# Memory attention: PSUM banks split 2 and 3 instead of 3 and 2 between score tiles and turned tiles

## The chip, the cores and the metric

The kernel runs on one core of one Trainium2 chip, as a single launch. The metric is the device time in microseconds; the lower the better. A core has four compute engines that run side by side, each with its own queue worked off in order: TensorE (PE in the profile; its weight loads are PEld), VectorE (DVE), ScalarE (ACT) and GpSimd (POOL). SyncE (SP) issues DMAs. PSUM is the memory that TensorE writes; this stage of the kernel uses it as 8 banks of 128 x 512 floats.

## The reference, cut to what matters

The program is two transformer layers of four parts (attention, routed FFN, memory attention, ternary FFN). The change lies in the third part, which for each of 2048 tokens and 8 heads repeats three times: scores against 256 memory rows, entmax-1.5 of the scores, weighted sum of the memory's values.

```python
Q = layernorm(hidden, g_state, b_state) @ Wq.T
K = (mn @ Wk.T).reshape(N, H, hd).transpose(1, 0, 2)
V = (mn @ Wv.T).reshape(N, H, hd).transpose(1, 0, 2)
xi = Q.reshape(B, S, H, hd).transpose(0, 2, 1, 3)
for _ in range(NUM_STEPS):                      # 3
    scores = jnp.einsum('bhsd,hnd->bhsn', xi, K) * beta
    w = entmax15(scores)                        # square(clip(x - tau, 0))
    xi = jnp.einsum('bhsn,hnd->bhsd', w, V)
out = xi.transpose(0, 2, 1, 3).reshape(B, S, H * hd) @ Wo.T
```

Its result is normalised and added to the residual.

## The kernel before, in words

All of this is in `memory_attention`. The matrices are folded ahead of it, so a step is one product: first-step scores are tokens times `K.M`, later ones are the weights of the step before times `K.G`, and the output is the last weights times `K.VO`.

**Units and periods.** A token tile (128 tokens, 16 of them) goes through 3 steps; a tile and a step together are a unit, 48 in all, in the order written out in `UNIT_TILES`. A unit has 8 heads in 4 pairs (b = 0 to 3); a pair fills one PSUM bank (128 x 512). The loop `for p in range(FIRST, END)` runs over periods, and each engine writes out its own part of period p. Unit i has its scores in period p = i, three rounds of threshold refinement in the periods after that, and its final weights, their transposition ("turning") and their squares in period i + 5 (`LAST` = 5). So in a period every engine works on units p to p - 5.

**TensorE in period p** (lines 1848 to 1866): scores of unit p for pairs 0, 1, 2 (`scores`, L1803, 8 matmul records a pair); where a new tile begins next, `turn` (L1836); half of up to 8 output products (`products`, L1827) or, where the period has none, 4 `idle_matmuls` (L1845, 8 records), which compute nothing that is used and write into a bank of the turned tiles; scores of pair 3; again idle matmuls where there are no products; the transposes of unit p - 5 for pairs 0 to 3 (`transposes`, L1815, 4 records a pair); the other half of the products. With the 8 products there are none of the idle ones, and the other way round.

**ScalarE in period p** (`parts`, `copies`, `squares`): 10 head-wise Relu of rounds 1 and 2 (L1886), copies of the score pairs 0 and 1 from PSUM to `Z` (L1874), 6 Relu of the last round, copy of pair 2, 5 Relu of round 0, the copy of a new tile's states where there is one (L1910), copy of pair 3, then the four squares of unit p - 5 (L1881), which read the turned pairs from PSUM and write the weights into `R`. After a tile's output: one scaling (L1921).

**GpSimd** does the Relu of the heads in `POOL_HEADS` (L1931, 11 a period) and small steps of the output's norm. **VectorE** does the statistics of each round (L1967), the 8 largest of each score row (L1960), and the short chains that end in the thresholds (L2000, L2033), for which both other engines' Relu wait.

**The banks.** PSUM holds `z_ps` (`SCORE_BANKS` banks), `T_ps` (`TURN_BANKS`), `y_ps` (2) and `h_ps` (1), 8 together. Pair b of unit i has the number n = 4 i + b and takes bank n modulo the count. The two waits in which the counts stand:

```python
if n >= SCORE_BANKS:
    pe.wait_ge(s_zc, n + 1 - SCORE_BANKS)    # L1796, scores: copies done
if n >= TURN_BANKS:
    pe.wait_ge(s_w, n + 1 - TURN_BANKS)      # L1810, transposes: squares done
```

`s_zc` counts ScalarE's copies of score pairs, `s_w` its squares. `idle_matmuls` has the second wait as well (L1843), with n = 4 i.

In periods 5 to 18, 35 to 42 and 45 TensorE has idle matmuls (23 periods; called idle periods below), in 19 to 34, 43, 44, 46 and 47 it has products (product periods). New tiles are turned in 9, 10, 20, 22, 23, 25, 27, 30, 31 and 34 of these, and before period 5 in each. After period 47 there are no scores, and the products come 16 a period.

Of the kernel before, what the change touches and what calls it, by code (L numbers as in the profile page):

```python
# [1686 lines left out]
def memory_attention(nc, K):  # L1687
# [11 lines left out]
    act_heads = lambda i, r: [h for h in range(H2) if h not in pool_heads(i, r)]  # L1699
    by_pool = lambda i, r: sum(len(pool_heads(j, r)) for j in range(i))  # L1700
    by_act = lambda i, r: sum(len(act_heads(j, r)) for j in range(i))
    SCORE_BANKS, TURN_BANKS = 3, 2
    LAST = NR + 2
    tile_of, step_of, unit_at, before = UNIT_TILES, [], {}, []
    for i, tile in enumerate(tile_of):
# [639 lines left out]
def sandwich(nc, w, out):  # L2345

    K = Shared()
    with ExitStack() as ctx:
        sb = lambda n, s, d=F32: ctx.enter_context(nc.sbuf_tensor(n, s, d))
        K.X, K.ident, K.ident_bf, K.mask = (sb("X", [P, NT, D]), sb("ident", [P, P]), sb("ident_bf", [P, P], BF16),  # L2350
                                            sb("mask", [P, P], BF16))
        K.mhalf = sb("mhalf", [P, NT])
        K.s_held = ctx.enter_context(nc.semaphore("s_held"))
        K.s_ternary = ctx.enter_context(nc.semaphore("s_ternary"))
        K.ternary = nc.dram_tensor("ternary", [P, 2, 2 * HC * P], F32, kind="Internal").ap()
        part = lambda prefix: {n[len(prefix):]: a for n, a in w.items() if n.startswith(prefix)}
        K.w_memory, K.w_ffn = part("L1_attn_"), part("L1_ffn_")
        with ExitStack() as stage:
            alloc_attention(nc, stage, K)
            K.w_proj_in = w["L0_attn_Wproj"]  # L2360
            attention_inputs(nc, K, w["L0_attn_Wqkv"], w["L0_attn_x"], [w["L0_attn_lambda_" + n] for n in ("q1", "k1", "q2", "k2")])
            attention_heads(nc, K)
            attention_output(nc, K)
        alloc_memory(nc, ctx, K)
        with ExitStack() as stage:
            alloc_routed(nc, stage, K)
            route(nc, K, part("L0_ffn_"))
            routed_ffn(nc, K)
            routed_output(nc, K)

        memory_attention(nc, K)
        ternary_ffn(nc, K, out)
# [26 lines left out]
```

## Time and profile before

| | |
|---|---|
| median of 3 runs | 1747.9 us (1746.5 to 1750.17) |
| the profiled execution, its own time | 1747.71 us |
| its span, first to last instruction | 1746.0 us |
| granted TensorE clock, mean over the span | 0.944 of full speed |
| memory attention in it | about 925 to 1610 us |
| periods 6 to 47 in it | 992 to 1545 us |

The span is 1.7 us shorter than the time of the same execution. Busy shares over the whole span mix four stages; the rows further down are those of the memory stage. In a row of the timeline the first number is the start in us from the span's start, the second the length of a run of like instructions, xN their count; brackets give the engine's idle time ahead of it and who ended that. On ScalarE consecutive instructions overlap by some 0.1 us, so the distance between two starts, not the length, is what one costs. A matmul group's length holds the drain of the last one.

### The profile page before, as it was taken

How to read it: one execution, taken by the hardware profiler on the slowest of the kernel's cores; microseconds unless marked ns; L12 is line 12 of the kernel's file. 1: busy time of each engine (PE TensorE's matmuls, PEld its weight loads, DVE VectorE, ACT ScalarE, POOL GpSimd, SP SyncE). 2: the span in 40 equal slices, each digit the busy share in tenths (PEclk: the TensorE clock that was granted, in tenths of full speed). 3: DMA queues.
4: the chain of work that ended last, by engine and by line, in shares of the span. 5: the costliest groups of instructions: out<-in, count | busy, mean ns of one | idle time of the engine just before them, and what ended most of it. 6: DMA issues, size and time to landing. Idle time of an engine off the chain costs nothing. (4 is left out here: it accounts for less than half of the span.)

```text
span 1746.0 us, 26940 instructions
## 1 busy us (share of the span) xinstructions
PE 1520.8 (87%) x8532; PEld 1024.7 (59%) x8532; DVE 1273.4 (73%) x3442; ACT 1092.4 (63%) x2352; POOL 1092.9 (63%) x1279
## 2 busy tenths in 40 slices
PE   7799999999999563688856899999999999987998
PEld 4333444334443142575645788888888888776565
DVE  5687888878886035734265999999999999973433
ACT  2146666666666510303124899999999999994332
POOL 7215665656657632033144899999999999974353
PEclk9789999999999866989987999999999999999899
DMA  5301010010100005712100000000000100000000
GB/s 193 109 23 35 21 36 21 23 36 20 36 22 2 1 0 202 259 70 97 49 0 1 1 1 1 1 1 1 1 1 1 49 1 1 1 1 1 0 25 25
DMA packets 39813, 59.85 MB, mean 34 GB/s; under 512 B 9132, under 2 KB 33592, under 8 KB 38776
## 3 DMA queue, kind: packets, MB, share of 16 engines
q1 hardware_dynamic: 39672, 58.13, 10.4%
q8 instruction: 69, 1.13, 0.3%
q14 instruction: 72, 0.59, 0.1%
HBM read 40.93 MB, written 16.78 MB: 33 GB/s over the span
## 5 line engine op out<-in xcount | busy, mean ns | idle before, releaser
L1931 POOL TENSOR_SCALAR c_R<-c_Z,c_negtau 128x256 f32<-128x256 f32 x519 | 588.5, 1164 | 51.2 <-DVE c_negtau L2000 29.1
L618 ACT ACTIVATE a_PT<-a_sc 128x512 f32<-128x512 f32 x576 | 317.7, 600 | 189.8 <-PE a_sc L686 185.0
L1886 ACT ACTIVATE c_R<-c_Z,c_negtau 128x256 f32<-128x256 f32 x1017 | 425.4, 515 | 3.2 <-DVE c_negtau L2000 1.6
L523 DVE TENSOR_REDUCE a_mpart<-a_nat 128x1 f32<-128x512 f32 (+3 forms) x640 | 364.0, 627 | 78.3 <-PE a_nat L653 41.2
L1967 DVE BATCH_NORM_STATS2 c_stat<-c_R 128x6 f32<-128x512 f32 x576 | 380.9, 678 | 2.1 <-ACT c_R L1886 2.0
L650 PE MATMUL a_nat<-KS,QS 96*128 96x512 bf16 (+3 forms) x768 | 242.6, 344 | 15.3 <-PEq L80 9.2
L1803 PE MATMUL c_z<-mem,c_R 128*128 128x256 f32 x1024 | 231.5, 379 | 0.0
L686 PE MATMUL a_sc<-QS,KS 128*128 128x512 bf16 (+3 forms) x768 | 220.2, 330 | 8.3 <-ACT a_PT L618 5.7
L490 POOL TENSOR_SCALAR_AFFINE_SELECT a_PT<-a_PT 128x512 f32<-128x512 f32 x128 | 79.0, 635 | 221.6 <-ACT a_PT L618 221.6
L1803 PEld LDWEIGHTS c_z<-mem,c_R 128*128 128x128 f32 x1024 | 193.1, 190 | 25.2
L1960 DVE MAX8 c_x<-c_Z 128x8 f32<-128x256 f32 x384 | 152.2, 408 | 26.2 <-ACT c_Z L1874 25.6
L686 PEld LDWEIGHTS a_sc<-QS,KS 128*128 128x128 bf16 x768 | 61.2, 97 | 179.5 <-ACT a_PT L618 148.6
L706 PE MATMUL a_OT<-a_PT,a_VH 128*32 128x512 f32 (+3 forms) x1536 | 153.7, 495 | 3.3 <-POOL a_PT L490 3.2
L1815 PE MATMUL c_T<-ident,c_R 128*128 128x128 f32 x768 | 106.7, 282 | 35.6 <-ACT c_R L1881 35.0
L1803 PE MATMUL c_z<-mem,c_hT 128*128 128x256 f32 x512 | 120.1, 389 | 8.7 <-ACT c_hT L1910 8.7
L650 PEld LDWEIGHTS a_nat<-KS,QS 96*128 96x128 bf16 x768 | 76.0, 99 | 79.1 <-DVE a_mpart L523 48.8
L1874 ACT ACTIVATE c_Z<-c_z 128x512 f32<-128x512 f32 x192 | 108.9, 584 | 20.9 <-PE c_z L1803 20.2
L1827 PE MATMUL c_y<-mem,c_R 128*128 128x256 f32 x512 | 121.7, 388 | 0.0
L1815 PEld LDWEIGHTS c_T<-ident,c_R 128*128 128x128 f32 x768 | 85.9, 142 | 56.4 <-ACT c_R L1881 46.4
L1881 ACT ACTIVATE c_R<-c_T 128x512 f32<-128x512 f32 x192 | 104.0, 594 | 22.5 <-PE c_T L1815 22.5
L1803 PEld LDWEIGHTS c_z<-mem,c_hT 128*128 128x128 f32 x512 | 99.2, 196 | 24.3 <-ACT c_hT L1910 9.2
L653 PE MATMUL a_nat<-mask,ident_bf 128*128 128x128 bf16 x512 | 106.4, 227 | 0.0
(319 smaller groups left out, 2233.5 us busy)
## 6 DMA issues: line engine op xcount, KB each, us to landing
qk_parts<-a_parts SPq DMA_DIRECT2D x16, 384.0 KB, 2.6
made<-m_made SPq DMA_DIRECT2D x24, 256.0 KB, 3.0
mem<-made SPq DMA_DIRECT2D x3, 2048.0 KB, 7.9
QS<-qk_parts SPq DMA_DIRECT2D x180, 32.0 KB
KS<-qk_parts SPq DMA_DIRECT2D x180, 32.0 KB
X<-in_L_attn_x_dram SPq DMA_DIRECT2D x4, 512.0 KB, 6.9
ternary<-a_W_T SPq DMA_DIRECT2D x1, 2048.0 KB, 6.3
mem<-in_L_ffn_wq_dram SPq DMA_DIRECT2D x1, 2048.0 KB, 14.4
```

Source lines behind the costliest of these rows:

```text
L523: dve.tensor_reduce(mpart[:, b, j:j + cnt, i, k0 // 512], src, AX.X, ALU.max).then_inc(s_max, 1)
L618: act.activation(PT[:, n % 3, c, :], sc[:, u % 2, :], ACT.Exp, scale=SCALE0).then_inc(s_exp, 1)
L650: ins = pe.matmul(out, QS[0:MROW, h.buf, j, q:q + P], KS[0:MROW, h.buf, j, b * T + k0:b * T + k0 + w], start=True, stop=diag >= w)
L686: ins = pe.matmul(sc[:, u % 2, col:col + w], KS[:, h.buf, j, b * T + kt * P:b * T + (kt + 1) * P], QS[:, h.buf, j, b * T + q0:b * T + q0 + ...
L706: ins = pe.matmul(OT[32 * c:32 * c + 32, q0:q0 + w], VH[:, h.buf, b * TB + kt, :], PT[:, n % 3, c, col:col + w], start=(kt == 0), stop=(kt ...
L1803: ins = pe.matmul(z_ps[:, n % SCORE_BANKS, e * NMEM:(e + 1) * NMEM], L, G[:, m, h, :], start=(m == 0), stop=(m == 1))
L1815: ins = pe.transpose(T_ps[:, n % TURN_BANKS, (2 * e + m) * P:(2 * e + m + 1) * P], whole(i, h)[:, m * P:(m + 1) * P], K.ident[:])
L1827: ins = pe.matmul(y_ps[:, k % 2, 0:D], weights(i, h, m), K.VO[:, m, h, :], start=(n == 0), stop=(n == 15))
L1886: act.activation(split(i, h) if r < NR else whole(i, h), Z[:, slot(i), h, :], ACT.Relu, bias=threshold(i, r, h)).then_inc(s_ra[r], 1)
L1931: pool.tensor_scalar(split(i, h) if r < NR else whole(i, h), Z[:, slot(i), h, :], threshold(i, r, h), 0.0, ALU.add, ALU.max).then_inc(s_rp ...
L1960: dve.max(x8[:, h, :], Z[:, slot(i), h, :]).then_inc(s_max, 1)
L1967: dve.bn_stats(stat[:, r, b, :], R[:, slot(i), b, :]).then_inc(s_stat, 1)
```

## The change

Two constants trade places: the score tiles take turns in two PSUM banks where they had three, and the turned tiles in three where they had two. The sum stays 8 banks. The wait of each kind of pair is then for the copy two pairs before instead of three, and for the square three pairs before instead of two. No instruction is added, removed or moved.

```diff
-    SCORE_BANKS, TURN_BANKS = 3, 2
+    SCORE_BANKS, TURN_BANKS = 2, 3
```

## Rows read from the trace of the kernel before

**Rows 1.** The page, part 1: busy us, share of the span, instructions.

```profile
PE 1520.8 (87%) x8532; PEld 1024.7 (59%) x8532; DVE 1273.4 (73%) x3442; ACT 1092.4 (63%) x2352; POOL 1092.9 (63%) x1279
```

**Rows 2.** Waits, 1000 to 1500 us: engine, line, who ended it, total us, times, longest.

```profile
PE c_T L1815 <- ACT c_R L1881: 24.5, 38, 2.0
ACT c_R L1881 <- PE c_T L1815: 11.7, 40, 1.4
```

**Rows 3.** Timeline, PE and ACT in idle period 12, 1069.9 to 1083.3 us.

```profile
1069.92 5.35 PE L1803 MATMUL c_z<-mem,c_R 128*128 128x256 f32 x24
1070.62 4.15 ACT L1886 ACTIVATE c_R<-c_Z,c_negtau 128x256 f32<-128x256 f32 x10
...
1074.66 1.06 ACT L1874 ACTIVATE c_Z<-c_z 128x512 f32<-128x512 f32 x2
...
1078.56 1.89 PE L1845 MATMUL c_T<-mem,ident 128*128 128x256 f32 x8
...
1080.29 1.04 PE L1815 MATMUL c_T<-ident,c_R 128*128 128x128 f32 x8
1080.52 0.57 ACT L1874 ACTIVATE c_Z<-c_z 128x512 f32<-128x512 f32 x1
1080.99 1.06 ACT L1881 ACTIVATE c_R<-c_T 128x512 f32<-128x512 f32 x2
...
1081.62 1.14 PE L1815 MATMUL c_T<-ident,c_R 128*128 128x128 f32 x8 [0.29 <-ACT c_R L1881]
1082.31 1.08 ACT L1881 ACTIVATE c_R<-c_T 128x512 f32<-128x512 f32 x2 [0.26 <-PE c_T L1815]
...
1083.29 0.94 ACT L1886 ACTIVATE c_R<-c_Z,c_negtau 128x256 f32<-128x256 f32 x2
```

**Rows 4.** Timeline, idle period 35, entered from a product period, 1373.9 to 1388.8 us.

```profile
1373.93 4.14 ACT L1886 ACTIVATE c_R<-c_Z,c_negtau 128x256 f32<-128x256 f32 x10
...
1385.33 1.04 PE L1815 MATMUL c_T<-ident,c_R 128*128 128x128 f32 x8
1385.96 1.08 ACT L1881 ACTIVATE c_R<-c_T 128x512 f32<-128x512 f32 x2 [1.38 <-PE c_T L1815]
...
1388.29 0.56 ACT L1921 ACTIVATE c_ys<-c_y,c_ynm,c_yr 128x256 f32<-128x256 f32 x1
1388.74 4.15 ACT L1886 ACTIVATE c_R<-c_Z,c_negtau 128x256 f32<-128x256 f32 x10
```

**Rows 5.** Timeline, product periods 20 and 21: a new tile's copy, then the scores.

```profile
1183.75 0.79 ACT L1910 ACTIVATE c_hT<-c_h,b_state,g_state 128x128 f32<-128x128 f32 x2
1184.43 0.59 ACT L1874 ACTIVATE c_Z<-c_z 128x512 f32<-128x512 f32 x1
...
1187.23 4.15 ACT L1886 ACTIVATE c_R<-c_Z,c_negtau 128x256 f32<-128x256 f32 x10
...
1188.27 5.34 PE L1803 MATMUL c_z<-mem,c_hT 128*128 128x256 f32 x24
```

**Rows 6.** Windows: bounds; us; PE, PEld, DVE, ACT, POOL busy; clock; DMA.

```profile
992.23:1158.37 166.14, 161.32 (x838) 140.63 (x837) 164.43 (x515) 162.71 (x382) 163.56 (x146) 1.00 0.00 1
1158.37:1372.95 214.58, 199.67 (x1034) 173.84 (x1033) 206.85 (x654) 208.41 (x487) 207.62 (x199) 0.99 0.00 1
1372.95:1489.14 116.19, 111.37 (x578) 97.12 (x577) 114.84 (x355) 112.37 (x262) 113.22 (x104) 1.00 0.05 19
1489.14:1544.75 55.61, 51.13 (x258) 44.61 (x257) 51.03 (x160) 51.44 (x119) 50.47 (x47) 0.97 0.00 1
```

**Rows 7.** Timeline of PE: what it ran at behind its longer waits.

```profile
968.23 7.13 PE L1803 MATMUL c_z<-mem,c_hT 128*128 128x256 f32 x24 [3.13 <-ACT c_hT L1910]
...
978.91 5.45 PE L1803 MATMUL c_z<-mem,c_hT 128*128 128x256 f32 x24 [1.60 <-ACT c_hT L1910]
...
1170.36 1.60 PE L1815 MATMUL c_T<-ident,c_R 128*128 128x128 f32 x8 [2.03 <-ACT c_R L1881]
1171.75 3.13 PE L1827 MATMUL c_y<-mem,c_R 128*128 128x256 f32 x8
...
1488.45 1.14 PE L1815 MATMUL c_T<-ident,c_R 128*128 128x128 f32 x8 [2.00 <-ACT c_R L1881]
```

## The prediction

> **What bounds the kernel now.** I read the page first [rows 1]: over the whole span no engine is near full but TensorE, and that share mixes four stages. So I went to the windows of the memory stage [rows 6]. The cuts are the starts of ScalarE's second pair of squares in periods 5, 18, 34, 43 and 47, so the four stretches hold periods 6 to 18, 19 to 34, 35 to 43 and 44 to 47: 13, 16, 9 and 4 periods. In the first of them VectorE, ScalarE, GpSimd and TensorE are busy 164.4, 162.7, 163.6 and 161.3 us of 166.1. All four are within 5 us of full; there is no single culprit, so a period's length must come from a loop of waits. The waits by line [rows 2] name it: TensorE's transposes wait for ScalarE's squares (24.5 us in 38 times) and the squares wait for the transposes (11.7 us in 40 times). The timeline [rows 3] shows the loop. In idle period 12 ScalarE begins its ten Relu at 1070.62 and those of the next period at 1083.29: 12.67 us. Inside it never waits but once, 0.26 us ahead of square 2, because transposes 2 may start only when square 0 has freed its bank (1081.62, right behind square 0, which began at 1080.99). TensorE waits once too, 0.29 us, for the same bank. So ScalarE's own work is 12.67 - 0.26 = 12.41 us a period, and TensorE's is 12.67 - 0.29 = 12.38. All times in a period are counted from T, the start of the ten Relu.
>
> **Part one, three turned banks.** Transposes 2 no longer wait for square 0, and transposes 3 do. In row terms [rows 3]: transposes of two pairs are 8 records in 1.04 us, of which 0.27 is the last one's own length, so a pair takes 0.44, and a pair's result is there 0.61 to 0.63 after its start (1385.33 to 1385.96 in [rows 4]). If transposes 0 start at t, square 0 runs from t + 0.62 to t + 1.22, transposes 3 can start at t + 1.31 behind transposes 2, and are ready by about t + 2.0, when ScalarE at one square per 0.48 us reaches square 3 at t + 2.06. The 0.26 us of ScalarE goes, in every one of the periods 5 to 52, and some 0.5 us of TensorE's. Worth at most 48 x 0.26 = 12.5 us. What is next late: GpSimd's 207.6 us busy in the second stretch of 214.6 [rows 6] are a floor there.
>
> **Part two, two score banks.** Scores of pair 2 of unit p now wait for the copy of pair 0 of the same unit, not for that of pair 3 of the unit before; pair 3 waits for the copy of pair 1. Behind the waiting instruction on TensorE's queue stand pair 2, four idle matmuls or products, pair 3, the other idle matmuls, and all transposes, for which ScalarE's squares wait. When does the copy of pair 0 end? ScalarE does it behind the ten Relu: it starts at T + 4.04 (1074.66 - 1070.62 [rows 3]) and, at 0.57 of length (the single copy at 1080.52) and 0.03 us to wake TensorE (square 0 from 1080.99 with 0.60, TensorE at 1081.62), releases at T + 4.64. When does TensorE come to pair 2 today? In idle periods it begins pair 0 at T - 0.70 (1069.92) and has 1.73 us a group of 8 (1078.56 to 1080.29), so it comes to pair 2 at T + 2.75. It would wait 1.9 us. In product periods it begins at T + 1.04 (1188.27 - 1187.23 [rows 5]) because the second half of the products lies behind the transposes, and comes to pair 2 at T + 4.49: a wait of 0.15 us. The same edit is dear in 23 periods and nearly free in the other 20.
>
> **An idle period, summed.** From the release four groups of 8 must run ahead of the transposes (pair 2, idle, pair 3, idle): T + 4.64 + 0.10 (a group's extra behind a wait, 1.14 against 1.04 in [rows 3]) + 4 x 1.73 = T + 11.66. Square 0 starts 0.62 later, T + 12.28, where it starts at T + 10.37 now (1080.99). From square 0 to the next Relu are 2.30 us now (1083.29 - 1080.99), less the wait 2.04. The new period is 14.32 us. With the copy's release this is a closed loop: the next release hangs on the next T. Against 12.67: +1.65 us. The trace has a near image of it: period 35 [rows 4], in which TensorE comes late because of the products ahead of it, starts its transposes at T + 11.40, lets ScalarE wait 1.38 us and lasts 1388.29 - 1373.93 = 14.36 us. With a new tile the turn adds 0.22 on TensorE, some 14.54.
>
> **A product period, summed.** From the release only three groups run ahead of pair 3's copy: T + 4.64 + 0.10 + 5.18 + 0.16 of drain + 0.04 = T + 10.12; ScalarE itself gets there at T + 9.90 (1080.52 - 1070.62). Transposes follow at T + 9.92, in time. Period 12.41 + 0.22 = 12.63 us. A new tile's copy adds 0.68 to ScalarE (1183.75 to 1184.43 [rows 5]) and covers the 0.22: 13.1 to 13.3, take 13.25, since pair 1's result comes some 0.15 late. A tile's scaling adds 0.45 (1388.29 to 1388.74 [rows 4]).
>
> **The sum by stretches**, each against its row [rows 6]:
> - Period 5: +1.6.
> - Periods 6 to 18, all idle, two with a turn: 11 x 14.32 + 2 x 14.54 = 186.6, less 166.1: +20.5.
> - Periods 19 to 34, all with products, eight with a turn, seven scalings inside: 8 x 12.63 + 8 x 13.25 + 7 x 0.45 = 210.2, less 214.6: -4.4. ScalarE, GpSimd (207.6) and VectorE (206.9) are all near this, so I take -4.
> - Periods 35 to 43: eight idle, one product, one scaling: 8 x 14.32 + 12.63 + 0.45 = 127.6, less 116.2: +11.4.
> - Periods 44 to 47 (product, idle, two product, one scaling, 2 x 0.41 for a sixth Relu in the drain): 12.63 + 14.32 + 2 x 12.63 + 0.45 + 0.82 = 53.5, less 55.6: -2.1. Most of this are two periods that follow a 2.9 us wait of TensorE today.
> - Periods 48 to 52 have no scores; only part one acts: 0.26 to 0.5 each, take -1.8.
> - Periods 0 to 4: copies follow scores at once, or the 10 Relu aren't there yet: 0, at most +1.
>
> Total 1.6 + 20.5 - 4 + 11.4 - 2.1 - 1.8 = +25.6. Against the profiled execution's own 1747.7 (0.2 below the median, so the same) that is 1773.
>
> **Rivals.**
> *A, the clock.* In idle periods TensorE would stand 1.85 us a period ahead of pair 2. The rows of TensorE behind its longer waits [rows 7] show what followed: after 3.13 us 24 scores took 7.13 instead of 5.35; after 2.03 us at 1170.36 the transposes took 1.60 for 1.14 and the products 3.13 for 1.89 (1.2 GHz instead of 2.4), 1.7 us lost; yet after 2.00 us at 1488.45 nothing, nor after 1.60 at 978.91. 1.85 lies between. What speaks against: both sides of the new wait are dense scores as at 978.91, while 1170.36 had sparse transposes around it. If it fell in each of 21 settled idle periods: 21 x 1.7 = 36 us, 1809; in half, 1791. The Trainium skill, "TensorE: Matmul & The Clock Gate", section on psum-queue depth-cycling, tells of a kernel whose micro-idles between groups at PSUM banks made the clock swing; by that rule this rival would come true, and the trace so far agrees only at one of its two waits of 2.0.
> *B, faster.* The release of pair 2 is hidden in idle periods as well. It is, if the scores begin at T + 1.19 or later (4.64 - 2 x 1.73), as in product periods. It would take TensorE 1.9 us later than in [rows 3], or the copy ahead of some Relu. Then each idle period is 12.41 to 12.5: 23 x -0.2 = -5, with the other terms (-8) 1735. Against it: idle matmuls lie ahead of the transposes, so nothing sits between these and the next scores.
> *C, no change.* Both waits are worth little since other engines' thresholds rule (GpSimd 163.6 of 166.1 busy): 1748. Against it: a loop of 14.3 through ScalarE and TensorE doesn't ask what the others do.
> *D, the idle loop is shorter than summed*, because groups wake faster or squares overlap: 0.5 us less in 21 periods, 1762.
>
> **How the numbers follow.** Forecast (with D) 0.76, about 1760 to 1782; A 0.14; B 0.06; C 0.04. The range must leave out no more than 0.2: 1757 to 1796 takes in the forecast and the lower half of A. About 0.2% (3.5 us) is what a measurement of this kernel can tell from no change. Faster 0.07 (B and a bit), same 0.04, slower 0.89.
>
> **What the profile of after would show.** Right: idle periods 14.2 to 14.4 us apart (squares of pair 2 or 3 by start); scores of pair 2 with a wait of about 1.85 for ScalarE's L1874 in 20 or more periods; square 0 waiting 1.7 to 1.9 for L1815; no 0.26 ahead of square 2; product periods 12.5 to 12.8. ScalarE's busy share in the first stretch falls from 98% to 87%. Wrong: if idle periods stay at 12.4 to 12.7 (B, C), or if scores' mean length rises above 379 ns and the granted clock falls below 1.00 in the first stretch (A). The weakest terms are the product stretch, where three engines are within 3% of each other, and the clock.

## The result and the profile after

The changed kernel takes **1771.09 us** (median of 4 executions, 1763.01 to 1771.76) against 1748.31 before: a ratio of 1.012, 95% interval 1.0088 to 1.0151. The forecast was 1773, and slower. The span of the profiled execution grew from 1746.0 to 1770.0 us, by 24.0; the forecast's sum was +25.6.

Both kernels issue the same instructions in the same order on every engine; only when they run has changed. Part 1 of the page says it by what it doesn't show: the busy times are those of [rows 1] within a few us.

```profile
PE 1522.8 (86%) x8532; PEld 1019.1 (58%) x8532; DVE 1270.2 (72%) x3442; ACT 1093.1 (62%) x2352; POOL 1097.7 (62%) x1279
```

The loss is waiting. The waits by line of 1000 to 1500 us answer to [rows 2]:

```profile
PE c_z L1803 <- ACT c_Z L1874: 43.0, 28, 2.3
ACT c_R L1881 <- PE c_T L1815: 31.0, 20, 1.6
DVE c_x L1960 <- ACT c_Z L1874: 28.4, 23, 2.0
POOL c_R L1931 <- DVE c_negtau L2033: 20.4, 21, 1.3
```

The first row is new: TensorE's scores wait for ScalarE's copies. Its old wait (transposes for squares, 24.5 us) is gone, and the squares' wait for the transposes has grown from 11.7 to 31.0 us in half as many places. The last two rows are VectorE and GpSimd, near full before, now waiting for copies and thresholds that come late. The timeline of idle period 12 beside [rows 3] shows both, TensorE and ScalarE only:

```profile
1081.12 3.62 PE L1803 MATMUL c_z<-mem,c_R 128*128 128x256 f32 x16
1081.90 4.15 ACT L1886 ACTIVATE c_R<-c_Z,c_negtau 128x256 f32<-128x256 f32 x10
1085.93 1.07 ACT L1874 ACTIVATE c_Z<-c_z 128x512 f32<-128x512 f32 x2
...
1086.57 1.99 PE L1803 MATMUL c_z<-mem,c_R 128*128 128x256 f32 x8 [1.83 <-ACT c_Z L1874]
...
1088.40 1.89 PE L1845 MATMUL c_T<-mem,ident 128*128 128x256 f32 x8
...
1090.12 1.89 PE L1803 MATMUL c_z<-mem,c_R 128*128 128x256 f32 x8
...
1091.85 1.89 PE L1845 MATMUL c_T<-mem,ident 128*128 128x256 f32 x8
1092.05 0.60 ACT L1874 ACTIVATE c_Z<-c_z 128x512 f32<-128x512 f32 x1
...
1093.58 1.95 PE L1815 MATMUL c_T<-ident,c_R 128*128 128x128 f32 x16
1094.21 2.06 ACT L1881 ACTIVATE c_R<-c_T 128x512 f32<-128x512 f32 x4 [1.56 <-PE c_T L1815]
...
1096.14 4.15 ACT L1886 ACTIVATE c_R<-c_Z,c_negtau 128x256 f32<-128x256 f32 x10
```

The 24 scores in a row have become 16 and 8, with 1.83 us between; then four groups, the 16 transposes in one go (no 0.29 between them), and the four squares in one go behind a wait of 1.56. From Relu to Relu 1096.14 - 1081.90 = 14.24 us, against 12.67. In product periods the same edit gains: the squares of periods 42, 43 and 44 start 12.58 us apart, against 12.67 and 12.84 before.

```profile
1503.98 2.06 ACT L1881 ACTIVATE c_R<-c_T 128x512 f32<-128x512 f32 x4 [1.57 <-PE c_T L1815]
1516.56 2.06 ACT L1881 ACTIVATE c_R<-c_T 128x512 f32<-128x512 f32 x4
1529.14 2.06 ACT L1881 ACTIVATE c_R<-c_T 128x512 f32<-128x512 f32 x4
```

The windows answer to [rows 6], cut at the ends of the last squares of the same periods (5, 18, 34, 43, 47), each 1.08 us behind the place where [rows 6] are cut:

```profile
996.12:1181.78 185.66, 161.80 (x838) 139.72 (x837) 162.41 (x511) 164.03 (x383) 164.18 (x144) 1.00 0.00 1
1181.78:1389.98 208.20, 200.51 (x1034) 171.38 (x1033) 203.41 (x646) 207.32 (x489) 202.83 (x194) 1.00 0.00 1
1389.98:1518.62 128.64, 113.43 (x578) 97.72 (x577) 113.81 (x357) 113.36 (x264) 118.24 (x106) 0.99 0.05 17
1518.62:1571.33 52.71, 50.02 (x258) 42.85 (x257) 50.19 (x160) 51.01 (x120) 47.56 (x45) 1.00 0.00 1
```

Less those of before: +19.5, -6.4, +12.4 and -2.9 us. Up to the end of period 5 there are +2.8, and behind period 47 -1.5. Together 24.0.

### The profile page after: what moved, and what is told of

The parts are those of the page before. It is cut to its first block and busy times, and to the rows that moved or that the text cites. A ratio compares the mean times of both kernels' runs of the same rounds, so it can differ in the third digit from the quotient of the medians.

```text
span 1770.0 us, 26939 instructions
## 1 busy us (share of the span) xinstructions
PE 1522.8 (86%) x8532; PEld 1019.1 (58%) x8532; DVE 1270.2 (72%) x3442; ACT 1093.1 (62%) x2352; POOL 1097.7 (62%) x1279
## 5 line engine op out<-in xcount | busy, mean ns | idle before, releaser
L1803 PE MATMUL c_z<-mem,c_R 128*128 128x256 f32 x1024 | 241.7, 384 | 42.1 <-ACT c_Z L1874 41.1
L1881 ACT ACTIVATE c_R<-c_T 128x512 f32<-128x512 f32 x192 | 99.0, 605 | 42.4 <-PE c_T L1815 42.4
L1827 PEld LDWEIGHTS c_y<-mem,c_R 128*128 128x128 f32 x512 | 96.4, 194 | 12.2
L1815 PE MATMUL c_T<-ident,c_R 128*128 128x128 f32 x768 | 98.1, 277 | 4.7 <-ACT c_R L1881 2.5
```

The lines of the kernel that those rows point to most:

```text
L1803: ins = pe.matmul(z_ps[:, n % SCORE_BANKS, e * NMEM:(e + 1) * NMEM], L, G[:, m, h, :], start=(m == 0), stop=(m == 1))
L1827: ins = pe.matmul(y_ps[:, k % 2, 0:D], weights(i, h, m), K.VO[:, m, h, :], start=(n == 0), stop=(n == 15))
```

## The experiments

All times are medians of 4 or 5 executions; the kernel before, run beside each set on the same chip, had 1748.2 (the first four), 1748.7 (the next four) and 1750.1 us (the last three). "Idle period" is the usual distance between the ends of squares in idle periods without a turn.

| kernel | banks (scores, turned) | us | ratio to before, 95% | idle period |
|---|---|---|---|---|
| before | 3, 2 | 1748 | 1 | 12.67 |
| the change | 2, 3 | 1771.1 | 1.0088 to 1.0151 | 14.25 |
| e1 | 2, 2 | 1789.6 | 1.0217 to 1.0265 | 14.63 |
| e2, idle work behind the transposes | 2, 3 | 1728.8 | 0.9863 to 0.9918 | 12.57 |
| e3, half the idle work | 2, 3 | 1734.9 | 0.9888 to 0.9944 | 12.53 |
| e4, three and three | 3, 3 | 1730.5 | 0.9882 to 0.9932 | 12.33 |
| e5, early copy | 2, 3 | 1728.5 | 0.9872 to 0.9905 | 12.33 |
| e6, idle work behind | 3, 2 | 1754.2 | 1.0027 to 1.0064 | 13.33 |
| e7, three and three, idle work behind | 3, 3 | 1729.9 | 0.9877 to 0.9911 | 12.48 |
| e8, shared bank | 2, 3 | 1777.1 | 1.0141 to 1.0184 | 14.26 |
| e9, idle work in the wait | 2, 3 | 1732.1 | 0.9876 to 0.9923 | 12.53 |
| e10, the change again | 2, 3 | 1773.4 | 1.0115 to 1.0164 | 14.25 |
| e11, wait filled | 2, 3 | 1770.2 | 1.0105 to 1.0148 | 14.26 |

**The two halves of the change, each alone.** e1 takes one bank from the scores and gives it to nobody.

```diff
-    SCORE_BANKS, TURN_BANKS = 2, 3
+    SCORE_BANKS, TURN_BANKS = 2, 2
```

> Part two of the change alone: two score banks, two turned banks (one bank is left unused). Theory of the loop (copy of pair 0, then four groups of TensorE ahead of the transposes, then the squares, then ten Relu, then the next copy of pair 0): an idle period of the changed kernel lasts 14.24 us; with two turned banks the 0.26 us ahead of square 2 comes back inside the loop, so 14.5 us in idle periods, and product periods 12.85 instead of 12.58. 48 periods x 0.26 = 12 us above the changed kernel: about 1783 us. Rival (the loss comes from the turned banks or from bank contention between three turned tiles): the time would be near before's 1748 us, with idle periods of 12.7 us.

Measured 1789.6 us. Idle periods last 14.63 us (1097.13 - 1082.50 here, between the ten Relu):

```profile
1082.50 4.15 ACT L1886 ACTIVATE c_R<-c_Z,c_negtau 128x256 f32<-128x256 f32 x10
...
1094.81 1.08 ACT L1881 ACTIVATE c_R<-c_T 128x512 f32<-128x512 f32 x2 [1.57 <-PE c_T L1815]
...
1096.15 1.09 ACT L1881 ACTIVATE c_R<-c_T 128x512 f32<-128x512 f32 x2 [0.26 <-PE c_T L1815]
...
1097.13 4.13 ACT L1886 ACTIVATE c_R<-c_Z,c_negtau 128x256 f32<-128x256 f32 x10
```

The score banks make the loss: the score bank alone costs 14.63 - 12.67 = 1.96 us in an idle period, and 0.1 us in a product period without a turn (12.96 in period 29 against 12.86). The third turned bank is worth 14.63 - 14.25 = 0.38 us a period, not 0.26: from the first square to the next Relu are 2.32 us with the wait and 1.93 without, because consecutive instructions of ScalarE overlap by 0.1 us, and a wait takes that too. This explains most of the 6 us above the expectation (48 x 0.12).

e4 gives the turned tiles a third bank and leaves the scores theirs. The ninth bank is saved by putting a new tile's turn into the unused half of that output bank which the period's products don't write; `turned_state` stands for `h_ps` in `turn` and in ScalarE's copy.

```diff
-    SCORE_BANKS, TURN_BANKS = 2, 3
+    SCORE_BANKS, TURN_BANKS = 3, 3
...
-        z_ps, T_ps, y_ps, h_ps = ps("z", [P, SCORE_BANKS, 512]), ps("T", [P, TURN_BANKS, 512]), ps("y", [P, 2, 512]), ps("h", [P, 512])
+        z_ps, T_ps, y_ps = ps("z", [P, SCORE_BANKS, 512]), ps("T", [P, TURN_BANKS, 512]), ps("y", [P, 2, 512])
+        def turned_state(tile, m):
+            some = outputs.get(begin[tile] - 1, [])
+            bank = 1 - some[0][0] % 2 if some else 0
+            return y_ps[:, bank, D + m * P:D + (m + 1) * P]
...
+                if some and some[0][0] >= 1:
+                    k = some[0][0] - 1
+                    pe.wait_ge(s_yst, 2 * k + 1)
+                    if output_end[k] < p - 1:
+                        pe.wait_ge(s_ys, k + 1)
```

> Part one of the change alone: three turned banks and still three score banks. The ninth bank is saved by turning a new tile's states into the unused half of that output bank which the products of the period don't write, with waits for its readers. Theory: pair 2 no longer waits for the copy of pair 0, and the 0.26 us ahead of square 2 is gone in every period; GpSimd's 12.43 us a period are next. Idle periods 12.43 to 12.5 us instead of 12.67, product stretch (periods 19 to 34) 207 to 209 us instead of 214.6, the whole about 1730 us. Rival (what part one gains is given back to GpSimd or VectorE, each within 2 us of full in the first stretch): idle periods stay at 12.6 to 12.7 us, time 1740 to 1748 us.

Measured 1730.5 us, idle periods 12.33 us. The window of its periods 6 to 18, which replaces 166.14 us of [rows 6]:

```profile
992.58:1154.29 161.71, 160.64 (x838) 140.77 (x837) 161.71 (x510) 161.71 (x383) 161.71 (x144) 1.00 0.00 1
```

VectorE, ScalarE and GpSimd show no gap at all in 161.7 us, TensorE 1.1. So part one does what it should, and with it every engine is full in these periods. Periods 19 to 34 take 207.7 us. The rival (the gain is given back elsewhere) falls.

**Is it the place of the idle work in the loop?** e2 leaves the change's banks and moves four of the eight idle matmuls behind the transposes, into the bank of the next pair.

```diff
                 if spare > 0:
-                    idle_matmuls(p - LAST, spare - spare // 2)
-                if exists(p - LAST):
-                    transposes(p - LAST, range(4))
+                if exists(p - LAST):
+                    transposes(p - LAST, range(4))
+                if spare > 0:
+                    idle_matmuls(p - LAST + 1, spare - spare // 2)
```

> The change, with the second half of each period's idle matmuls issued behind the transposes instead of ahead of them (as the products are), into the bank of the next turned pair. The same instructions, another place. Theory of the loop: one group of 1.73 us leaves the path from the copy of pair 0 to the transposes, and the next scores start 1.73 us later, so that pair 2 waits 0.1 to 0.2 us instead of 1.83. Idle periods like product periods, 12.5 to 12.6 us instead of 14.24; about 21 x 1.66 = 35 us less than the changed kernel, 1736 us, which would be faster than before. Rival (two score banks cost ScalarE or TensorE something by themselves, wherever the idle work stands): idle periods stay above 13.5 us, time above 1758 us.

Measured 1728.8 us, 42 less than the change and 1.1% faster than before. Its timeline in an idle period:

```profile
1078.13 1.99 PE L1845 MATMUL c_T<-mem,ident 128*128 128x256 f32 x8
1078.90 4.17 ACT L1886 ACTIVATE c_R<-c_Z,c_negtau 128x256 f32<-128x256 f32 x10
...
1079.96 5.63 PE L1803 MATMUL c_z<-mem,c_R 128*128 128x256 f32 x24
...
1091.48 4.18 ACT L1886 ACTIVATE c_R<-c_Z,c_negtau 128x256 f32<-128x256 f32 x10
```

The scores begin 1.06 us behind the ten Relu instead of 0.78 ahead of them, and the 1.83 us wait is gone from the run of 24. The same waits, the same instructions; all the loss is undone by one group's place. The whole came 7 us below the expectation, as the slow periods where idle and product periods meet went as well (periods 35 and 45 take 12.60 and 12.58 us here, 14.26 and 14.25 in the change).

e9 puts the other half of the idle work into the wait itself; e3 leaves half of it out (2 and 2 instead of 4 and 4; no result rests on it).

```diff
-                    scores(p, (0, 1, 2))
+                    scores(p, (0, 1))
+                if spare > 0:
+                    idle_matmuls(p - LAST, spare // 2)
+                if exists(p):
+                    scores(p, (2,))
...
-                if spare > 0:
-                    idle_matmuls(p - LAST, spare // 2)
```

> The change, with the first half of the idle matmuls between score pairs 1 and 2 instead of 2 and 3: into the wait itself. Same instructions, the transposes still behind the second half. Theory of the loop: what counts is how many groups of TensorE stand between the copy of pair 0 and the transposes, three here instead of four: idle periods 12.35 to 12.6 us, the whole about 1730 us, without falls of the clock in them. Rival (idle work directly ahead of the transposes is the cost, whatever stands in front): idle periods stay above 13.5 us, time above 1755 us.

```diff
-                    idle_matmuls(p - LAST, spare // 2)
+                    idle_matmuls(p - LAST, spare // 4)
...
-                    idle_matmuls(p - LAST, spare - spare // 2)
+                    idle_matmuls(p - LAST, spare // 4)
```

> The change, with half as many idle matmuls (2 and 2 instead of 4 and 4 in an idle period; they feed no result). Theory of the loop: the path from copy to transposes is shorter by two half groups, 1.73 us, so 12.5 us in idle periods and about 1736 us in all, if the clock holds. TensorE would then stand about 1.8 us ahead of pair 2 with less work around it; each period in which its clock falls to 1.2 GHz costs some 1.7 us, so between 1736 and, with a fall in every idle period, 1770 us. Rival (idle matmuls have no part in the loss): 1771 us with the wait ahead of pair 2 grown from 1.83 to 3.5 us.

Measured 1732.1 and 1734.9 us, idle periods 12.53 us in both. Three ways to have three groups instead of four between release and transposes all end near 12.5: what counts is the number of groups behind the wait. In e3 the wait is still there, and four of its periods lasted 14.2 to 14.7 us (10, 14, 36 and 46, each with a fall of the clock behind the wait); one of its normal ones:

```profile
1073.38 4.16 ACT L1886 ACTIVATE c_R<-c_Z,c_negtau 128x256 f32<-128x256 f32 x10
...
1078.06 1.99 PE L1803 MATMUL c_z<-mem,c_R 128*128 128x256 f32 x8 [1.84 <-ACT c_Z L1874]
...
1079.89 1.03 PE L1845 MATMUL c_T<-mem,ident 128*128 128x256 f32 x4
```

**Is it the moment of the copy?** e5 leaves TensorE as the change has it and lets ScalarE copy pair 0 five Relu earlier in idle periods.

```diff
+                early = exists(p) and exists(p - LAST) and len(outputs.get(p, [])) < VO_RATE
                 for r in (1, 2):
                     if exists(p - 2 - r):
                         parts(p - 2 - r, r)
+                    if early and r == 1:
+                        copies(p, (0,))
                 if exists(p):
-                    copies(p, (0, 1))
+                    copies(p, (1,) if early else (0, 1))
```

> The change, and in idle periods ScalarE copies score pair 0 between its Relu of round 1 and those of round 2 (five Relu earlier). Nothing moves on TensorE. Theory of the loop: the copy of pair 0 ends at about T + 2.6 instead of T + 4.6, before TensorE comes to pair 2 at T + 2.75, so the 1.83 us wait goes though the idle matmuls stay ahead of the transposes. Idle periods 12.3 to 12.5 us instead of 14.24; the whole about 1730 us. Rival (it is TensorE's order of work that costs, whenever the copy is made, as the move of the idle matmuls might also be read): above 1755 us.

Measured 1728.5 us, idle periods 12.33. TensorE's wait for the copies, 43.0 us in the change, is 8.6:

```profile
PE c_z L1803 <- ACT c_Z L1874: 8.6, 12, 2.0
```

The loop is cut from ScalarE's side as well as from TensorE's. The rival that TensorE's order alone costs falls.

**Is e2's gain that of the move alone?** e6 makes the same move in the kernel before.

> The kernel before (three score banks, two turned) with the second half of the idle matmuls behind the transposes. It tells what that move is worth without the other banks. Theory: the idle periods become like product periods, 12.85 instead of 12.67 us (20 x 0.18 = +4 us), and the slow ones where the two kinds meet get shorter (periods 35, 45, and the two falls of the clock after 19 and 45: -6 to -9 us): about 1744 us. Rival (the gain of the run with both is the move's, not the banks'): 1730 us.

Measured 1754.2 us, slower than before, and 10 above what I expected. Idle periods take 13.33 us, not 12.85. The waits of 1000 to 1500 us show the one I had left out:

```profile
ACT c_Z L1874 <- PE c_z L1803: 10.7, 20, 0.5
...
PE c_T L1845 <- ACT c_R L1881: 4.3, 21, 0.2
```

With two turned banks the moved idle matmuls take the bank of square 2 and must wait for that square; the next scores come later, and now ScalarE's copy waits for them. Banks and place of the idle work belong together: the change alone and the move alone lose (+23 and +6 us), both together gain (-19).

**Both cures together**, e7: three and three banks and the moved idle work.

> Three and three banks (a new tile's turn into the unused half of an output bank) with the second half of the idle matmuls behind the transposes. Theory: idle periods stay at 12.33 us as with three and three alone, and its slow periods where the kinds meet (13.9 us in 35, 13.9 and 14.5 in 45 and 47) come down by some 4 us: about 1726 us. Rival (GpSimd's thresholds or another engine are the bound by then): 1729 to 1731 us, no gain over either alone.

Measured 1729.9 us, within its executions' spread (1727.4 to 1730.9) of e2, e4 and e5. The rival's number held; which engine is the bound by then, no run here separates. Periods 35 and 45 came down as expected (12.63 and 12.36 us, from 13.88 and 13.90 in e4), but idle periods rose from 12.33 to 12.48 and a few more elsewhere ate the rest. Four different cures end at 1728 to 1731 us.

**The control for e4's saved bank**, e8: two and three, with the turn in the output bank.

> The change (two and three), with the new tile's turn in the output bank as in the run with three and three: the control for that way of saving a bank. Theory: it costs nothing, 1771 us, and the step from here to three and three is the third score bank alone (-40 us). Rival (the sharing or its waits bring a gain or a loss of their own): off 1771 by more than 4 us.

Measured 1777.1 us, outside the 4 us I allowed. Its usual periods are those of the change (14.26, and 12.58 to 12.61 us against 12.57 to 12.59), so the sharing costs next to nothing in them. But four of its 23 idle periods lasted 15.95 us and period 36 16.39. TensorE's rows of two neighbours:

```profile
1032.31 2.80 PE L1808 MATMUL c_z<-mem,c_R 128*128 128x256 f32 x8 [1.86 <-ACT c_Z L1886]
...
1048.25 1.99 PE L1808 MATMUL c_z<-mem,c_R 128*128 128x256 f32 x8 [1.85 <-ACT c_Z L1886]
```

Behind one wait of 1.86 us the 8 scores took 2.80 instead of 1.99, and the next group, 2.82 instead of 1.89, was slow too: the granted clock is 0.50 from 1034 to 1036 us, so 1.2 GHz. Behind the next wait, as long, it is 1.00 (1048 to 1052 us), so 2.4. This is rival A of the prediction, at 5 of its 21 waits of 1.84 to 1.88 us (the fifth in product period 43) and at its three of 2.29, 2.30 and 2.57. Only one execution of e8 has a trace, so it isn't shown whether the shared bank has a part in these falls.

**The clock in the change itself.** Its own trace has two such places, in periods 5 and 36. There is none behind the 21 waits of 1.82 to 1.86 us, and none behind a third longer one, 2.27 us in period 46. e10 runs it again.

> The changed kernel once more, for the clock. Theory: the 1.83 us wait of each idle period is long enough that the clock sometimes falls behind it (about 1.7 us each time; 2 such periods in the first trace, 7 in the trace of the control with the shared bank, for waits of the same length), so another trace shows another number and other places of periods of 16 us, and executions spread by several us: 1764 to 1782. Rival (the falls belong to the program, at the two waits over 2.2 us): again exactly in periods 5 and 36, spread under 2 us.

Measured 1773.4 us (1770.5 to 1778.2). The three long waits in the first trace, two of them with a fall, and the three in the second:

```profile
984.73 2.64 PE L1803 MATMUL c_z<-mem,c_hT 128*128 128x256 f32 x8 [2.55 <-ACT c_Z L1874]
...
1409.22 3.64 PE L1803 MATMUL c_z<-mem,c_R 128*128 128x256 f32 x8 [2.27 <-ACT c_Z L1874]
...
1550.42 1.99 PE L1803 MATMUL c_z<-mem,c_R 128*128 128x256 f32 x8 [2.27 <-ACT c_Z L1874]
```

```profile
986.37 2.57 PE L1803 MATMUL c_z<-mem,c_hT 128*128 128x256 f32 x8 [2.54 <-ACT c_Z L1874]
...
1410.83 3.68 PE L1803 MATMUL c_z<-mem,c_R 128*128 128x256 f32 x8 [2.28 <-ACT c_Z L1874]
...
1552.12 1.99 PE L1803 MATMUL c_z<-mem,c_R 128*128 128x256 f32 x8 [2.29 <-ACT c_Z L1874]
```

On the places the rival was right: twice the same, at two of the scores' three waits for a copy over 2.2 us, and none behind the 21 shorter ones. That the length of the wait decides it is not shown: waits of 2.27 to 2.29 us were followed by a fall in period 36 and by none in period 46, in both traces alike. On the spread (7.7 us) the rival was wrong. Behind waits for a copy e8's trace has eight falls, not seven as the expectation says, three of them behind the longer waits. What makes the executions differ, and what gave the single 1763.0 in the first set, no trace here shows.

e11 fills the wait with four more idle matmuls between pairs 1 and 2 and leaves the rest.

```diff
-                    scores(p, (0, 1, 2))
+                    scores(p, (0, 1))
+                if spare > 0:
+                    idle_matmuls(p - LAST, spare // 2)
+                if exists(p):
+                    scores(p, (2,))
...
                 if spare > 0:
                     idle_matmuls(p - LAST, spare // 2)
```

> The change, with 4 more idle matmuls (8 records, 1.73 us) between score pairs 1 and 2 of each idle period, 12 instead of 8: the wait is filled with work that feeds nothing, the loop from the copy to the transposes is left as it is. Theory: idle periods still 14.24 us with the wait cut to about 0.1 us, and no fall of the clock in them, so the changed kernel's time less its falls, 1765 to 1768 us, and a spread of 1 to 2 us. Rival (TensorE's load is a bound of its own in the changed kernel): idle periods grow towards 16 us, time near 1800 us.

Measured 1770.2 us (1769.3 to 1773.4), idle periods 14.26. TensorE has work where it waited, and a period is no longer for it:

```profile
1080.93 1.89 PE L1845 MATMUL c_T<-mem,ident 128*128 128x256 f32 x8
1082.94 1.99 PE L1803 MATMUL c_z<-mem,c_R 128*128 128x256 f32 x8
```

The falls of periods 5 and 36 are gone (36 takes 14.72 us instead of 16.34); one came in product period 46, behind a wait of 2.30 us. The time is 2 us above the expectation and the spread (4 us) is wider than the 1 to 2 expected. Part of the time is that fall, part are periods 35 and 45, which TensorE enters late and which now take 15.6 us instead of 14.3: there the added group is on the path. The rival (TensorE's load is a bound of its own) falls. In the change's settled idle periods the load of TensorE isn't what costs; the latency around the loop is.

## Why the prediction was right

- *The bound, a loop of waits between near-full engines*: shown. Three experiments on TensorE's side (e2, e3, e9) and one on ScalarE's (e5) open the same loop, and e4 shows all engines full without it in periods 6 to 18.
- *An idle period of 14.32 us*: 14.25. The wait for the copy was 1.83 (1.85 forecast). The squares' wait was 1.56, outside the 1.7 to 1.9 forecast: square 0 starts at T + 12.31 as summed (1094.21 - 1081.90; 12.28 forecast), but ScalarE comes to it later, since its copy of pair 3 now starts at T + 10.15 (1092.05) instead of T + 9.90. The term that was too large is "2.30 less 0.26 = 2.04" from first square to next Relu: 1.93, since the wait had also cost an overlap.
- *A product period of 12.63 us*: 12.57 to 12.59; with a turn 13.05 to 13.07 instead of 13.25, and with a scaling as well 13.43 to 13.45 instead of 13.70.
- *By stretches*: periods 6 to 18 in 185.7 us (186.6 forecast), 19 to 34 in 208.2 (210.2), 35 to 43 in 128.6 (127.6), 44 to 47 in 52.7 (53.5). The mis-sized term of the second is the period with a turn: the eight of them make 1.7 of the 2.0 us between 210.2 and 208.2. ScalarE's own sum for one, 12.41 + 0.68 = 13.09, is already above the 13.05 to 13.07 measured, so the some 0.15 that I added for pair 1's late result doesn't show in the period. I had also taken -4 for -4.4, for fear of GpSimd's 207.6 us [rows 6] as a floor. The stretch, at 208.2, didn't reach it (nor did e4's, at 207.7), and the figure isn't fixed either: over the same 16 periods GpSimd is now busy 202.8 us, with 194 instructions instead of 199, each 1.04 us long. A busy sum between two cuts of another engine holds whatever work happens to fall between them. The 1.0 us above the sum in the third stretch is the fall of the clock in period 36 (some 1.65 us) less the 0.07 in each idle period.
- *Period 5*: +2.8 instead of +1.6 (with 0.4 us gained ahead of the stage). Its wait was 2.55 us, since a threshold held up the ten Relu by 1.19 us, as one did before (1.18). The fall of the clock behind it makes the difference: 1.6 + 1.7 - 0.4 = 2.9. Behind period 47: -1.5 instead of -1.8.
- *Rival A, the clock*: 0.14, for a fall in many settled idle periods. In the change it came at 2 of 24 waits, of 2.55 and 2.27 us, where a late threshold or a tile's scaling lengthened the 1.83 that I had worked out; I had not priced these. Each fall cost 1.7 us: from pair 2's scores to pair 3's are 5.24 us in period 5 (984.73 to 989.97) against 3.55 in period 12, and period 36 lasts 16.34 us where 14.25 and a scaling make 14.7. The terms that were too large offset these 3.4 us: the total is 1.6 us off, its parts in order by +1.2, -1.0, -2.4, +1.0, -0.8 and +0.3, and that they partly cancel is luck. In e8 falls came at 5 of the 21 waits of 1.84 to 1.88 us, so the rival was a near neighbour, not a remote one. The rule of the Trainium skill, "TensorE: Matmul & The Clock Gate", section on psum-queue depth-cycling, agrees with e8's falls and with periods 5 and 36, and not with the 21 shorter waits of the change nor with its 2.27 us in period 46.
- *Rival B (faster)* didn't come, but its condition was the right one: e2 makes the scores begin at T + 1.06 and e5 makes the copy earlier, the two ways it named, and both gave 1728 to 1729 us, somewhat below its 1735. *C (no change)* fell, and *D* (1762, a loop 0.5 us shorter) was off by the size: it was 0.07 shorter.

## What to carry to other kernels

With several engines near full, a buffer's count is worth what its wait does to the loop it closes: write down when the release comes and when the waiter arrives, both from the same start, and count what is queued behind the waiter until the loop closes; here one score bank cost 1.9 to 2.0 us in the periods with 1.9 us between the two (14.25 against 12.33, 14.63 against 12.67), and 0.1 to 0.2 in those with 0.15 (periods 29 and 21: 12.96 against 12.86, 12.59 against 12.39); the turned bank that came in exchange gave 0.3 to 0.4 back. A filler of idle work isn't free because its engine has room: in the change each group between the copy's release and the transposes cost 1.7 us an idle period, behind them none. With two turned banks the place behind them cost too (e6, 0.66 us). Move buffers and the order of the work together; alone, the new split and the new order each made this kernel slower, and together they made it 1.1% faster than before.

## What the runs showed that I had not expected

A third turned bank is worth 0.34 to 0.38 us a period where the wait it removes shows 0.26. TensorE's clock is less certain than a wait's length: of the scores' waits for a copy of 2.18 to 2.58 us in all traces here, the change's and e1, e2, e3, e5, e8, e9, e10, e11, fourteen were followed by slow scores and five weren't (2.57 in e2, 2.31 in e5, and those of period 46 in the change, 2.27, e10, 2.29, and e1, 2.18); of those of 1.82 to 1.88 us none of 21 in the change, none of 21 in e10, 2 of 21 in e3 and 5 of 21 in e8. What tells the one from the other stays open. And a copy that ScalarE makes five Relu earlier is worth 43 us over the change, as much as the best move on TensorE.
